# One seed sum moved into a convolution, and two groups of ten sums of the first gate block changed about, in an eight-core transformer layer

## The chip, the cores and the metric

The kernel runs on the 8 cores of one Trainium2 chip. Each core computes one of 8 sequences (2048 tokens of 2048 features) from its first to its last step; the cores exchange nothing. The metric is the device time in microseconds (us) of the slowest core.

## The reference

Each sequence passes three sub-layers: a feed-forward with ternary weights, a recurrent block (RG-LRU) and the same feed-forward again.

```python
x = x + 0.5 * ffn(layernorm(x), W)           # 2048 -> 2048
x = x + attn(layernorm(x), Wl, ..., Wo, bo)
x = x + 0.5 * ffn(layernorm(x), W)

# attn: H = 2560
left = gelu(x @ Wl + bl)
r_in = x @ Wr + br
u = causal_conv4(r_in) + conv_b              # 4 taps, per channel
r = sigmoid(u @ Wa + ba); i = sigmoid(u @ Wi + bi)
log_a = -8 * softplus(-lam) * r
h_t = exp(log_a) * h_(t-1) + sqrt(max(1 - exp(2*log_a), 1e-12)) * (i * u)
y = (left * h) @ Wo + bo
```

The change touches the end of the projections (x @ Wl and x @ Wr) and the start of the gates (u @ Wa and u @ Wi).

## The kernel before

**Engines.** Every engine runs a list written out by hand, in that order; semaphores join the lists. TensorE (PE) multiplies, VectorE (DVE) and ScalarE (ACT) work on the products, SyncE (SP) and GpSimd (POOL) start transfers. A wait blocks everything behind it on its engine.

**Products.** A 2 x 2 block product (two channel tiles of 128, two halves of 1024 tokens) is made from seven products, P1 to P7, in place of eight (Winograd's form of Strassen's method). Its operands are sums of blocks, made by DVE, and the outputs are collected in PSUM: the sum of P6 and a kept copy of P5, written by DVE into the slot of P3, is "the seed", and P7 and P3 wait for it. P4 waits for a further sum, C22 (P7 + kept P5).

**Projections.** `pair_product` (L997) runs 19 pairs of channel tiles, k = 0 to 18, 16 matmuls of 512 columns per product. For the last pair PE's order is P6, P2, P7, P3, P4, behind P4 of pair 17. DVE makes the seed in `seed_pair` (L1703) and C22 in `join_c22` (L1716, or L1719 for a left pair such as 18). Pairs 8 to 17 give r_in, and `convolve(b)` turns tile b into u: two multiply-adds over the tile (L1726), a one-column cast (L1739), a last multiply-add (L1740). Before, DVE runs `convolve(18)`, then in the turn n = 18 of its loop the seed of pair 18, `convolve(19)` and C22 of pair 18.

**Bringing back u.** 13 of the 20 tiles of u lie in memory and are brought back by SP in three groups (`bring_back`, L550; semaphores `u_in[0]` to `u_in[2]`): 5 tiles when P6 of pair 18 is done, 4 when P7 is, 4 when P4 is.

**Gates.** Tile 0 is multiplied directly (`direct_gate`, L1010, 160 matmuls over 20 tiles of u, of which the 13 come last); the eighth, thirteenth and seventeenth tile in its order wait for the three groups. When the third group is there, POOL loads the weights of tile 1 (`wgt`, L682 and L685). Then come 19 blocks, n = 1 to 19, of seven products of 20 matmuls each (`gate_product`, L1075). For n = 1 PE's order is P1, P5, P2, P6, then P1 of n = 2, then P7 of n = 1, P5 of n = 2, P3 and P4 of n = 1. Their right operands over the tokens are made once by DVE: tu1 (for P5) and tu2 (for P6) early, tu4 (for P4, L1829, ten sums), and for P7 the first half of ten u tiles, overwritten by a difference (L1862, ten sums; P1 to P4 of the direct gates must be done reading it: `gt_mm` 4). They count on `g_tu`: 20 for tu1 and tu2, and in the kernel before 40 when both further tens are there. `sum_w(m, i)` (L1816, L1819, L1821, L1824) makes the weight sums `gs` of block m; L1869 is the gates' seed and L1879 their C22. `one_minus`, `drive`, `times_beta` and `scan` (L1771 to L1804) are the recurrence of one tile and half.

Of the kernel before, what the change touches and what calls it, by code (L numbers as in the profile page):

```python
# [12 lines left out]
ALU = mybir.AluOpType  # L13
# [38 lines left out]
NP = 19  # L52
FIRST_R, LAST_R = 8, 17
# [140 lines left out]
def gate_done(n, p):  # L194

    return 4 + GATE.index((n, p)) + 1
# [635 lines left out]
def tensor_program(pe, M, S):  # L832
# [99 lines left out]
    for n, (b, p) in enumerate(PROJ):  # L932
# [8 lines left out]
        for i in range(KD):  # L941
            if n == 1 and i == 8:
                flip_zn(NTL - 1)
            k, c = divmod(i, 8)
# [86 lines left out]
    def gate_product(n, p):  # L1031

        raw = M.wgt[n % 2]
        left, o = {P1: (raw, 2560), P2: (raw, 3840), P4: (raw, 0), P5: (M.gs[0], 0),
                   P6: (M.gs[1], 0), P7: (M.gs[2], 0), P3: (M.gs[3], 0)}[p]
        slot = M.pq[wino_slot(n, p)]
        if p == P1:
            pe.wait_ge(S.wg_in[n % 2], 16 * (n // 2 + 1))
            if n > 2:
                pe.wait_ge(S.g_c21, n - 2)  # L1040
            else:
                pe.wait_ge(S.gt_ev, 1 if n == 1 else 4)
        elif p == P5:
            pe.wait_ge(S.g_sum, 4 * (n - 1) + 1)
            if n > 1:
                pe.wait_ge(S.g_c11, n - 1)
            else:
                pe.wait_ge(S.gt_ev, 2)
                pe.wait_ge(S.g_tu, 16)
        elif p == P2:  # L1050
            pe.wait_ge(S.g_cp, n)
        elif p == P6:
            pe.wait_ge(S.g_sum, 4 * (n - 1) + 2)
            pe.wait_ge(S.g_cp, n)
            if n == 1:
                pe.wait_ge(S.g_tu, 20)
        elif p == P7:
            pe.wait_ge(S.g_sum, 4 * (n - 1) + 3)
            pe.wait_ge(S.g_seed, n)
            if n == 1:  # L1060
                pe.wait_ge(S.g_tu, 40)
        elif p == P3:
            pe.wait_ge(S.g_sum, 4 * (n - 1) + 4)
            pe.wait_ge(S.g_seed, n)
        else:
            pe.wait_ge(S.g_c22, n)
        for c in range(10):
            for q in range(2):
                k = q * 512
                right = {P1: M.u[c][:, 1024 + k:1536 + k], P2: M.u[c + 10][:, 1024 + k:1536 + k],  # L1070
                         P3: M.u[c + 10][:, k:k + 512], P7: M.u[c][:, k:k + 512],
                         P5: M.tu1[c][:, k:k + 512], P6: M.tu2[c][:, k:k + 512],
                         P4: M.tu4[c][:, k:k + 512]}[p]
                fresh = p in (P1, P5)
                mm = pe.matmul(slot[:, k:k + 512], left[:, o + c * 128:o + (c + 1) * 128], right,  # L1075
                               start=(fresh and c == 0), stop=(c == 9), skip_group_check=not fresh)
        mm.then_inc(S.gt_mm, 1)
# [351 lines left out]
def vector_program(v, M, S):  # L1429
# [270 lines left out]
    def seed_pair(k):  # L1700
        v.wait_ge(S.pr_mm, pair_done(k, P6))
        v.wait_ge(S.p_p5, k + 1)
        v.tensor_tensor(M.pr[wino_slot(k + 1, P3)][:], M.pr[wino_slot(k + 1, P6)][:], M.p5[:],  # L1703
                        ALU.add).then_inc(S.p_seed, 1)
# [13 lines left out]
        else:  # L1718
            v.tensor_tensor(M.p5[:], src[:], M.p5[:], ALU.add).then_inc(S.p_c22, 1)  # L1719

    def convolve(b):

        rin, uacc = M.rin[b % 2], M.uacc[b % 2]
        v.wait_ge(S.cv_a, b + 1)
        for d in (3, 2):
            then(v.scalar_tensor_tensor(uacc[:, d:], rin[:, 0:T - d], vcol(VCW, 20 * (3 - d) + b),  # L1726
                                        uacc[:, d:], ALU.mult, ALU.add))
        if b < SPILLED:
            out = M.u[18 + b % 2]
            if b < 2:  # L1730
                for i in range(4):
                    v.wait_ge(S.lf_st[i], 144)
            else:
                v.wait_ge(S.u_st[b % 2], 16 * (b // 2))
        else:
            out = M.u[b]
            if b >= 18:
                v.wait_ge(S.u_st[b % 2], 96 if b % 2 else 112)
        step(v.tensor_copy(out[:, 0:1], uacc[:, 0:1]))  # L1739
        v.scalar_tensor_tensor(out[:, 1:], rin[:, 0:T - 1], vcol(VCW, 40 + b), uacc[:, 1:], ALU.mult,  # L1740
                               ALU.add).then_inc(S.cv_done, 1)
# [9 lines left out]
    turn_sum(3, M.Tz[3], M.Z[1][0], M.Tz[1])  # L1751
    for n in range(NP):
        m = n + 1
        seed_pair(n)
        if m < NP:
            sum_pair(m, 0)
            sum_pair(m, 1)
        if is_right(n - 1):
            convolve(2 * (n - 1 - FIRST_R) + 1)
        join_c22(n)  # L1760
        if m < NP:
            sum_pair(m, 2)
            sum_pair(m, 3)
        for c in W_SUMS[n]:
            sums_w(c)
        if is_right(n):
            convolve(2 * (n - FIRST_R))

    def one_minus(t):
        v.wait_ge(S.g_exp, t + 1)  # L1770
# [55 lines left out]
    lo, hi = half(0), half(1)  # L1826

    def turned_u(out, x, y):
        v.tensor_tensor(out[:], x, y, ALU.subtract).then_inc(S.g_tu, 1)  # L1829

    v.wait_ge(S.pr_mm, pair_done(NP - 1, P4))
    v.wait_ge(S.u_in[0], 80)
    for c in range(6):
        if c == 2:
            v.wait_ge(S.u_in[1], 64)
        turned_u(M.tu1[c], M.u[c][:, lo], M.u[c][:, hi])
    v.wait_ge(S.g_tu, 6)
    for c in range(6):
        turned_u(M.tu2[c], M.u[c + 10][:, lo], M.tu1[c][:])
    v.wait_ge(S.u_in[2], 64)  # L1840
    for c in range(6, 10):
        turned_u(M.tu1[c], M.u[c][:, lo], M.u[c][:, hi])
    v.wait_ge(S.g_tu, 16)
    for c in range(6, 10):
        turned_u(M.tu2[c], M.u[c + 10][:, lo], M.tu1[c][:])
    for i in range(4):
        sum_w(1, i)
    one_minus(0)
    k = drive(0, 0)
    times_beta(0, 0, k)  # L1850
    scan(0, 0)
    v.wait_ge(S.g_tu, 20)
    v.wait_ge(S.lf2_st, 64)
    for c in range(10):
        turned_u(M.tu4[c], M.u[c + 10][:, hi], M.tu2[c][:])
    one_minus(1)
    k = drive(0, 1)
    times_beta(0, 1, k)
    scan(0, 1)
    v.wait_ge(S.gt_mm, 4)  # L1860
    for c in range(10):
        v.tensor_tensor(M.u[c][:, lo], M.u[c + 10][:, lo], M.u[c][:, lo], ALU.subtract).then_inc(S.g_tu, 1)  # L1862
    for n in range(1, KH):
        m = n + 1
        if 1 < n < KH - 1:
            times_beta(n - 1, 1, k)
        v.wait_ge(S.gt_mm, gate_done(n, P6))
        v.wait_ge(S.g_p5, n)
        v.tensor_tensor(M.pq[wino_slot(n, P3)][:], M.pq[wino_slot(n, P6)][:], M.gr[0][:],  # L1869
                        ALU.add).then_inc(S.g_seed, 1)  # L1870
        if n == KH - 1:
            times_beta(n - 1, 1, k)
        if n > 1:
            scan(n - 1, 1)
        if m < KH:
            sum_w(m, 0)
            sum_w(m, 1)
        v.wait_ge(S.gt_mm, gate_done(n, P7))
        v.tensor_tensor(M.gr[0][:], M.pq[wino_slot(n, P7)][:], M.gr[0][:], ALU.add).then_inc(S.g_c22, 1)  # L1879
        if m < KH:  # L1880
            sum_w(m, 2)
        k = drive(n, 1)
        one_minus(2 * n)
        if m < KH:
            sum_w(m, 3)
        j = drive(n, 0)
        times_beta(n, 0, j)
        scan(n, 0)
        one_minus(2 * n + 1)
# [124 lines left out]
```

## Time and profile before

| | |
|---|---|
| three runs | 1916.69, 1920.09, 1920.59 us; median 1920.09 |
| profiled execution, its own time | 1915.9 us |
| span of its slowest core, 7 | 1914.3 us |
| spans of all cores | 1901.0 to 1914.3 us |
| busy on core 7 | PE 1816.1, DVE 1166.0, ACT 795.5, POOL 185.5 us |
| transfers | 296.07 MB, mean 155 GB/s |

The profile is of one execution, in microseconds from the first instruction. A name such as `u` or `wgt` stands for all tiles of that kind. The busy time of PE says how much of the span it had a matmul under way; the end of a matmul is modelled, so that a block of 20 matmuls that reads 4.48 us is followed 4.32 us after its start by the next one.

### The profile page before, as it was taken

The page shows a single profiled execution, that of the slowest core. Times are in us where ns is not written, and L with a number is a line of the kernel's source. Part 1 is how long each engine was busy: PE and PEld are TensorE (multiplying, and loading weights), DVE is VectorE, ACT ScalarE, POOL GpSimd, SP SyncE. Part 2 cuts the span into 40 slices and gives each one's busy share as a digit, 9 for nine tenths or more (in the row PEclk, how much of TensorE's full clock was granted, in tenths as well). Part 3 has the DMA queues.
Part 4 walks back from the last instruction along what each step waited for, and adds up shares of the span by engine and source line. Part 5 has one row for each costly group of instructions (what it writes and reads, how often), then busy time and mean ns, then how long its engine had stood idle before and what let it go on. Part 6 is the DMA issues. An engine that isn't in the chain of part 4 may idle for free.

```text
span 1914.3 us, 23907 instructions; the slowest of 8 cores (1901.0 to 1914.3 us)
## 1 busy us (share of the span) xinstructions
PE 1816.1 (95%) x8582; PEld 830.7 (43%) x8582; DVE 1166.0 (61%) x1352; ACT 795.5 (42%) x734; POOL 185.5 (10%) x320
## 2 busy tenths in 40 slices
PE   0598999999999999999999999999999999999998
PEld 0244444444444444434444444444444444444443
DVE  6665662543337777746665656656666656675554
ACT  4678775222223333334656565665661000001110
POOL 2000101032211111000000000000001000000000
PEclk9999999999999999999999999999999999999999
DMA  9656555479996776766554645445349667657763
GB/s 294 221 146 206 181 167 122 95 154 157 165 147 118 128 133 110 110 191 107 118 110 97 132 80 116 97 94 111 73 151 318 208 186 232 187 154 253 216 180 121
DMA packets 146245, 296.07 MB, mean 155 GB/s; under 512 B 70416, under 2 KB 74640, under 8 KB 133840
## 3 DMA queue, kind: packets, MB, share of 16 engines
q0 software_dynamic: 40160, 193.48, 44.6%
q1 hardware_dynamic: 105968, 101.05, 18.8%
q8 instruction: 70, 1.15, 0.3%
q14 instruction: 47, 0.39, 0.1%
HBM read 250.97 MB, written 113.25 MB: 190 GB/s over the span
## 4 chain that ended last, share of the span: by engine, by line
PE 84%; DMA 7%; DVE 4%; ACT 2%; issue 2%; POOL 1%; another core or an unknown queue 0%; SPq 0%; DVEq 0%; ACTq 0%; POOLq 0%
PE pp L1075 29%; PE pp L997 22%; PE pp L1090 13%; PE pp L884 9%; PE pp L835 9%; DMA wf<-WfT 3%; DMA gatB<-s_g 2%; PE pp L949 1%; DMA u<-s_u 1%; DVE uacc L1726 1%; DMA wr<-s_w 1%; PE pp L904 1%; DMA wgt<-WG 1%; DMA x<-xN 0%; DMA s_x<-x 0%
## 5 line engine op out<-in xcount | busy, mean ns | idle before, releaser
L835 PE MATMUL pp<-wq,xqT 128*128 128x512 fp8e4 x1024 | 226.8, 383 | 3.5 <-ACT wq L1236 2.9
L997 PE MATMUL pp<-tz,ws 128*128 128x512 f16 x912 | 204.9, 381 | 2.7 <-DVE pp L1703 2.7
L1075 PE MATMUL pp<-u,gs 128*128 128x512 bf16 x760 | 170.1, 379 | 2.8 <-DVE pp L1869 2.8
L1075 PE MATMUL pp<-u,wgt 128*128 128x512 bf16 x760 | 170.2, 379 | 0.0
L1075 PE MATMUL pp<-tu,gs 128*128 128x512 bf16 x760 | 170.2, 379 | 0.0
L835 PEld LDWEIGHTS pp<-wq,xqT 128*128 128x128 f16 x1024 | 100.3, 99 | 123.4 <-issue 8.4
L1090 PE MATMUL pp<-wo,gatB 128*128 128x512 bf16 x640 | 138.6, 379 | 1.4 <-DMA gatB<-s_g 1.4
L1090 PE MATMUL pp<-wo,gatA 128*128 128x512 bf16 x640 | 138.6, 379 | 0.0
L997 PEld LDWEIGHTS pp<-tz,ws 128*128 128x128 bf16 x912 | 89.6, 98 | 111.8 <-issue 5.4
L997 PE MATMUL pp<-z,wv 128*128 128x512 f16 x608 | 137.4, 379 | 0.0
L1573 DVE SCALAR_TENSOR_TENSOR z<-pp,tok,z 128x1024 f32<-128x1024 f32 (+1 forms) x57 | 71.9, 1264 | 78.8 <-PE pp L884 78.8
L1726 DVE SCALAR_TENSOR_TENSOR uacc<-rin,vecs,uacc 128x2045 f32<-128x2045 f32 (+1 forms) x40 | 93.9, 2348 | 37.8 <-ACT uacc L1316 35.7
L884 PE MATMUL pp<-wr,S 128*128 128x512 fp8e4 x512 | 113.3, 379 | 1.8 <-DMA wr<-s_w 1.8
L1075 PEld LDWEIGHTS pp<-u,gs 128*128 128x128 bf16 x760 | 74.3, 98 | 92.7 <-issue 3.2
L1075 PEld LDWEIGHTS pp<-u,wgt 128*128 128x128 bf16 x760 | 74.4, 98 | 89.6
L1075 PEld LDWEIGHTS pp<-tu,gs 128*128 128x128 bf16 x760 | 74.1, 98 | 90.1 <-issue 1.2
L1797 DVE TENSOR_TENSOR_SCAN gi<-ga,misc,gi 128x1024 f32<-128x1024 f32 x40 | 93.9, 2347 | 4.0 <-DVE gi L1791 4.0
L1090 PEld LDWEIGHTS pp<-wo,gatB 128*128 128x128 bf16 x640 | 62.6, 98 | 77.2 <-issue 1.9
L1090 PEld LDWEIGHTS pp<-wo,gatA 128*128 128x128 bf16 x640 | 62.6, 98 | 75.5
L1896 DVE TENSOR_TENSOR xs<-pp,xs 128x512 f32<-128x512 f32 x64 | 44.1, 689 | 76.8 <-PE pp L1090 76.7
L997 PEld LDWEIGHTS pp<-z,wv 128*128 128x128 bf16 x608 | 59.5, 98 | 71.7
L1160 ACT ACTIVATE yy<-z,tok,tok 128x2048 f32<-128x2048 f32 x16 | 33.5, 2094 | 136.6 <-DVE xqq L1475 126.3
(175 smaller groups left out, 2500.5 us busy)
## 6 DMA issues: line engine op xcount, KB each, us to landing
wgt<-WG POOLq DMA_DIRECT2D x20, 960.0 KB, 11.7
x<-xN POOLq DMA_DIRECT2D x16, 1024.0 KB, 6.9
wf<-WfT POOLq DMA_DIRECT2D x16, 1024.0 KB, 35.9
s_x<-x POOLq DMA_DIRECT2D x16, 1024.0 KB, 5.5
s_x<-vbo POOLq DMA_DIRECT2D x16, 1024.0 KB, 19.7
xs<-s_x SPq DMA_DIRECT2D x64, 256.0 KB, 4.9
s_x<-xs SPq DMA_DIRECT2D x64, 256.0 KB, 3.5
z<-s_x POOLq DMA_DIRECT2D x16, 1024.0 KB, 6.7
```

The lines of the kernel that those rows point to most:

```text
L835: return pe.matmul(p[:, q * 512:(q + 1) * 512], M.xqT[0][j % len(M.xqT[0])][:, c * 128:(c + 1) * 128], M.wqh[h][c][:, q * 512:(q + 1) * 51 ...
L884: mm = pe.matmul(slot[:, q * 512:(q + 1) * 512], left[:, o + c * 128:o + (c + 1) * 128], M.wr[2 * p + c // 4][:, w:w + 512], start=(fresh ...
L904: t = pe.transpose(M.ptr[3][:, c * 128:(c + 1) * 128], M.zn[:, c * 128:(c + 1) * 128], M.ident[:])
L949: mm = pe.matmul(M.pr[n][:, q * 512:(q + 1) * 512], w, M.Z[k][p][:, o:o + 512], start=(i == 0), stop=(i == KD - 1))
L997: mm = pe.matmul(slot[:, q * 512:(q + 1) * 512], left[:, o + c * 128:o + (c + 1) * 128], right[:, m:m + 512], start=(fresh and c == 0), st ...
L1075: mm = pe.matmul(slot[:, k:k + 512], left[:, o + c * 128:o + (c + 1) * 128], right, start=(fresh and c == 0), stop=(c == 9), skip_group_ch ...
L1090: mm = pe.matmul(M.pq[wo_slot(n)][:, (n % 2) * 512:(n % 2 + 1) * 512], M.gat[tb // 8][c][:, (tb % 8) * 128:(tb % 8 + 1) * 128], w, start=( ...
L1160: a.activation(out=M.y[1][:], in_=M.x[1][j % NX[1]][:], func=AF.Identity, scale=tok(M, NS2, j), bias=tok(M, NB2, j)).then_inc(S.v_done, 1)
L1573: v.scalar_tensor_tensor(out, slot[:, cols], tok(M, SC2, 2 * n + j), out, ALU.mult, ALU.add).then_inc(S.w_ev, 1)
L1726: then(v.scalar_tensor_tensor(uacc[:, d:], rin[:, 0:T - d], vcol(VCW, 20 * (3 - d) + b), uacc[:, d:], ALU.mult, ALU.add))
L1797: v.tensor_tensor_scan(M.gi[kh][:], M.ga[:], M.gi[kh][:], misc(M, HL if kh else ZERO), ALU.mult, ALU.add).then_inc(S.g_scan, 1)
L1896: v.tensor_tensor(M.xs[n % NXS][:], M.pq[wo_slot(n)][:, (n % 2) * 512:(n % 2 + 1) * 512], M.xs[n % NXS][:], ALU.add).then_inc(S.wo_ev, 1)
```

## The change

It has two parts. In the first, the seed of projection pair 18 is made inside `convolve(18)`, after its two first multiply-adds, no longer behind it. In the second, the ten differences that P7 of the first gate block reads are made where the ten tu4 sums stood, between the two halves of tile 0's recurrence; the ten tu4 sums are made in the turn n = 1, behind the seed and two weight sums; P7 then waits for 30 on `g_tu`, and P4 for 40.

```diff
@@ gate_product (TensorE)
         elif p == P7:
             pe.wait_ge(S.g_sum, 4 * (n - 1) + 3)
             pe.wait_ge(S.g_seed, n)
             if n == 1:
-                pe.wait_ge(S.g_tu, 40)
+                pe.wait_ge(S.g_tu, 30)
...
         else:
             pe.wait_ge(S.g_c22, n)
+            if n == 1:
+                pe.wait_ge(S.g_tu, 40)
@@ convolve and its caller (VectorE)
-    def convolve(b):
+    def convolve(b, seeded=None):
...
+        if seeded:
+            seed_pair(seeded)
         step(v.tensor_copy(out[:, 0:1], uacc[:, 0:1]))
...
-        seed_pair(n)
+        if m < NP:
+            seed_pair(n)
...
         if is_right(n):
-            convolve(2 * (n - FIRST_R))
+            convolve(2 * (n - FIRST_R), m if m == NP - 1 else None)
@@ the gates' start (VectorE)
     scan(0, 0)
-    v.wait_ge(S.g_tu, 20)
-    v.wait_ge(S.lf2_st, 64)
+    v.wait_ge(S.gt_mm, 4)
     for c in range(10):
-        turned_u(M.tu4[c], M.u[c + 10][:, hi], M.tu2[c][:])
+        turned_u(M.u[c][:, lo], M.u[c + 10][:, lo], M.u[c][:, lo])
     one_minus(1)
...
     scan(0, 1)
-    v.wait_ge(S.gt_mm, 4)
-    for c in range(10):
-        v.tensor_tensor(M.u[c][:, lo], M.u[c + 10][:, lo], M.u[c][:, lo], ALU.subtract).then_inc(S.g_tu, 1)
     for n in range(1, KH):
...
         if m < KH:
             sum_w(m, 0)
             sum_w(m, 1)
+        if n == 1:
+            v.wait_ge(S.g_tu, 20)
+            v.wait_ge(S.lf2_st, 64)
+            for c in range(10):
+                turned_u(M.tu4[c][:], M.u[c + 10][:, hi], M.tu2[c][:])
```

On VectorE, the end of the projections stands like this before (`uacc_170` is the work tile of `convolve(18)`, `uacc_171` that of `convolve(19)`, the row that writes `pp` the seed of pair 18, the last one C22 of pair 18):

```order
L1726 SCALAR_TENSOR_TENSOR uacc_170<-rin_168,vecs,uacc_170 128x2045
L1726 SCALAR_TENSOR_TENSOR uacc_170<-rin_168,vecs,uacc_170 128x2046
L1739 CAST u_166<-uacc_170 128x1
L1740 SCALAR_TENSOR_TENSOR u_166<-rin_168,vecs,uacc_170 128x2047
L1703 TENSOR_TENSOR pp<-pp,p_139 128x1024
L1726 SCALAR_TENSOR_TENSOR uacc_171<-rin_169,vecs,uacc_171 128x2045
L1726 SCALAR_TENSOR_TENSOR uacc_171<-rin_169,vecs,uacc_171 128x2046
L1739 CAST u_167<-uacc_171 128x1
L1740 SCALAR_TENSOR_TENSOR u_167<-rin_169,vecs,uacc_171 128x2047
L1719 TENSOR_TENSOR p_139<-pp,p_139 128x1024
```

and like this in the changed kernel, whose lines carry other numbers:

```order
L1728 SCALAR_TENSOR_TENSOR uacc_170<-rin_168,vecs,uacc_170 128x2045
L1728 SCALAR_TENSOR_TENSOR uacc_170<-rin_168,vecs,uacc_170 128x2046
L1705 TENSOR_TENSOR pp<-pp,p_139 128x1024
L1743 CAST u_166<-uacc_170 128x1
L1744 SCALAR_TENSOR_TENSOR u_166<-rin_168,vecs,uacc_170 128x2047
L1728 SCALAR_TENSOR_TENSOR uacc_171<-rin_169,vecs,uacc_171 128x2045
L1728 SCALAR_TENSOR_TENSOR uacc_171<-rin_169,vecs,uacc_171 128x2046
L1743 CAST u_167<-uacc_171 128x1
L1744 SCALAR_TENSOR_TENSOR u_167<-rin_169,vecs,uacc_171 128x2047
L1721 TENSOR_TENSOR p_139<-pp,p_139 128x1024
```

The seed has passed two instructions; between it and C22 stand now six instructions where four stood, and C22 has the same ones ahead of it as before.

On VectorE at the gates' start, from the end of tile 0's first half to C22 of block 1, before (`u_148` to `u_157` are the tiles that P7 reads, `tu_0_204` to `tu_9_213` are tu4; of each ten the first stands here):

```order
L1804 TENSOR_TENSOR lg_218<-gi_225,lg_218 128x1024
L1829 TENSOR_TENSOR tu_0_204<-u_158,tu_0_194 128x1024
...
L1771 TENSOR_SCALAR ge<-ge 128x1024
...
L1804 TENSOR_TENSOR lg_219<-gi_226,lg_219 128x1024
L1862 TENSOR_TENSOR u_148<-u_158,u_148 128x1024
...
L1869 TENSOR_TENSOR pp<-pp,gr_223 128x1024
L1816 TENSOR_TENSOR gs_214<-wgt_172 128x1280
L1819 TENSOR_TENSOR gs_215<-gs_214,wgt_172 128x1280
L1879 TENSOR_TENSOR gr_223<-pp,gr_223 128x1024
```

and in the changed kernel:

```order
L1809 TENSOR_TENSOR lg_218<-gi_225,lg_218 128x1024
L1834 TENSOR_TENSOR u_148<-u_158,u_148 128x1024
...
L1776 TENSOR_SCALAR ge<-ge 128x1024
...
L1809 TENSOR_TENSOR lg_219<-gi_226,lg_219 128x1024
L1870 TENSOR_TENSOR pp<-pp,gr_223 128x1024
L1821 TENSOR_TENSOR gs_214<-wgt_172 128x1280
L1824 TENSOR_TENSOR gs_215<-gs_214,wgt_172 128x1280
L1834 TENSOR_TENSOR tu_0_204<-u_158,tu_0_194 128x1024
...
L1885 TENSOR_TENSOR gr_223<-pp,gr_223 128x1024
```

Ahead of the gates' seed stand ten instructions fewer, and ahead of C22 as many as before. The order on the other engines is unchanged.

## Rows read from the trace of the kernel before

**Rows 1.** The page, busy time: us (share of the span) and instructions.
```profile
PE 1816.1 (95%) x8582; PEld 830.7 (43%) x8582; DVE 1166.0 (61%) x1352; ACT 795.5 (42%) x734; POOL 185.5 (10%) x320
```

**Rows 2.** Spans of the cores and mean granted TensorE clock: the three slowest.
```profile
core 1: 1912.8 us, clock 0.997
...
core 3: 1911.8 us, clock 0.996
...
core 7: 1914.3 us, clock 0.996
```

**Rows 3.** TensorE's wait for u, core 7: us in total, times, longest.
```profile
PE pp L1010 <- DMA u<-s_u: 4.1, 2, 2.5
```

**Rows 4.** Timeline of PE, core 7: start, us, what, [idle before <- releaser].
```profile
798.55 3.62 PE L997 MATMUL pp<-z,wv 128*128 128x512 f16 x16
804.89 5.30 PE L997 MATMUL pp<-tz,ws 128*128 128x512 f16 x16 [2.73 <-DVE pp L1703]
...
813.48 3.62 PE L997 MATMUL pp<-tz,w 128*128 128x512 f16 x16
816.94 10.52 PE L1010 MATMUL pp<-u,wgt 128*128 128x512 bf16 x48
829.07 3.61 PE L1010 MATMUL pp<-u,wgt 128*128 128x512 bf16 x16 [1.61 <-DMA u<-s_u]
835.22 22.57 PE L1010 MATMUL pp<-u,wgt 128*128 128x512 bf16 x96 [2.53 <-DMA u<-s_u]
...
870.57 4.48 PE L1075 MATMUL pp<-tu,gs 128*128 128x512 bf16 x20
874.89 4.48 PE L1075 MATMUL pp<-u,wgt 128*128 128x512 bf16 x20
882.12 4.48 PE L1075 MATMUL pp<-u,gs 128*128 128x512 bf16 x20 [2.76 <-DVE pp L1869]
```

**Rows 5.** Timeline of DVE, core 7, end of the projections and first use of u.
```profile
796.22 4.80 DVE L1726 SCALAR_TENSOR_TENSOR uacc<-rin,vecs,uacc 128x2045 f32<-128x2045 f32 x2 [3.54 <-ACT uacc L1316]
801.19 0.16 DVE L1739 CAST u<-uacc 128x1 bf16<-128x1 f32 x1 [0.17 <-DVE uacc L1726]
...
803.52 1.23 DVE L1703 TENSOR_TENSOR pp<-pp,p 128x1024 f32<-128x1024 f32 x1
...
811.95 1.22 DVE L1719 TENSOR_TENSOR p<-pp,p 128x1024 f32<-128x1024 f32 x1
820.22 1.29 DVE L1829 TENSOR_TENSOR tu<-u 128x1024 bf16<-128x1024 bf16 x2 [7.06 <-DMA u<-s_u]
```

**Rows 6.** Transfers and clock, core 7, 2 us stretches: busy per engine, PEclk, DMA share, GB/s.
```profile
806.00:808.00 2.00, 2.00 (x6) 0.75 (x5) 1.90 (x2) 0.00 (x0) 0.00 (x0) 0.50 1.08 152
...
810.00:812.00 2.00, 2.00 (x11) 0.91 (x10) 2.00 (x2) 0.00 (x0) 0.00 (x0) 1.00 0.57 188
```

**Rows 7.** Timeline of DVE, core 7, first gate block.
```profile
860.33 6.10 DVE L1829 TENSOR_TENSOR tu<-u,tu 128x1024 bf16<-128x1024 bf16 x10
...
874.63 6.10 DVE L1862 TENSOR_TENSOR u<-u,u 128x1024 bf16<-128x1024 bf16 x10
880.65 1.22 DVE L1869 TENSOR_TENSOR pp<-pp,gr 128x1024 f32<-128x1024 f32 x1
...
886.71 1.22 DVE L1879 TENSOR_TENSOR gr<-pp,gr 128x1024 f32<-128x1024 f32 x1 [3.18 <-PE pp L1075]
```

**Rows 8.** Transfer started by POOL between 858 and 859, core 7: us to landing.
```profile
wgt<-WG POOLq DMA_DIRECT2D x1, 320.0 KB, 13.7
```

**Rows 9.** The same two places of PE's timeline on core 1.
```profile
811.65 3.61 PE L997 MATMUL pp<-tz,w 128*128 128x512 f16 x16 [1.35 <-DVE p L1719]
...
879.60 6.16 PE L1075 MATMUL pp<-u,gs 128*128 128x512 bf16 x20 [3.90 <-DVE pp L1869]
```

**Rows 10.** P7 of the first gate block in PE's timeline on core 3.
```profile
880.82 4.48 PE L1075 MATMUL pp<-u,gs 128*128 128x512 bf16 x20 [2.19 <-DVE pp L1869]
```

**Rows 11.** Transfers into `u`, core 7, 795 to 860: landing time after issue.
```profile
DMA to landing us min/median/max: 12.2/15.2/18.7
```

More of the change, by code:

```diff
@@ L1828, in turned_u @@
     def turned_u(out, x, y):
-        v.tensor_tensor(out[:], x, y, ALU.subtract).then_inc(S.g_tu, 1)
+        v.tensor_tensor(out, x, y, ALU.subtract).then_inc(S.g_tu, 1)
     v.wait_ge(S.pr_mm, pair_done(NP - 1, P4))
@@ L1835, in vector_program @@
             v.wait_ge(S.u_in[1], 64)
-        turned_u(M.tu1[c], M.u[c][:, lo], M.u[c][:, hi])
+        turned_u(M.tu1[c][:], M.u[c][:, lo], M.u[c][:, hi])
     v.wait_ge(S.g_tu, 6)
     for c in range(6):
-        turned_u(M.tu2[c], M.u[c + 10][:, lo], M.tu1[c][:])
+        turned_u(M.tu2[c][:], M.u[c + 10][:, lo], M.tu1[c][:])
     v.wait_ge(S.u_in[2], 64)
     for c in range(6, 10):
-        turned_u(M.tu1[c], M.u[c][:, lo], M.u[c][:, hi])
+        turned_u(M.tu1[c][:], M.u[c][:, lo], M.u[c][:, hi])
     v.wait_ge(S.g_tu, 16)
     for c in range(6, 10):
-        turned_u(M.tu2[c], M.u[c + 10][:, lo], M.tu1[c][:])
+        turned_u(M.tu2[c][:], M.u[c + 10][:, lo], M.tu1[c][:])
     for i in range(4):
```

## The prediction, on record before the changed kernel ran

> **What bounds the kernel now.** I read the busy times first: PE has a matmul under way for 1816.1 us, 95% of the span [rows 1], so only what shortens PE's idle time or its slow stretches can show. Next the spans of the cores: core 7 ends last, cores 1 and 3 are 1.5 and 2.5 us shorter [rows 2], so a change counts by what it gives on these three. Then the list of PE's waits and PE's timeline at the two edited places. At the end of the projections P7 of pair 18 waits 2.73 us for the seed, and its 16 matmuls then take 5.30 us, 1.68 more than the 3.62 of the same block before it [rows 4]. In that stretch the granted clock is 0.50, TensorE's 1.2 GHz level in place of 2.4 [rows 6]. Behind it PE waits 4.1 us in two pieces for the tiles of u that come back from memory [rows 3], up to 835.22 [rows 4]. In the gates' first block P7 waits 2.76 us for the gates' seed [rows 4]. That one is 2.19 us on core 3 and 3.90 on core 1 [rows 9, 10].
>
> **Part one, the seed of pair 18.** PE's block P2 starts at 798.55; a block of 16 is passed in 3.46 us, so P7 could start at 802.01, while it starts at 804.89 [rows 4]. The seed may be made as soon as P6 is done, which is when P2 starts, give or take its last matmul. Before, it stands at 803.52, behind the last multiply-add of the convolution [rows 5]. Now it takes the place of the one-column cast at 801.19, ends after 1.23 us at 802.42, and with the 0.14 us that PE took after it before (804.75 to 804.89), P7 starts at 802.56: 2.33 us earlier, and with a wait of 0.55 us instead of 2.88, perhaps at full clock, which would give 1.68 us more.
>
> But P4 waits for C22, and C22 on DVE has the same instructions ahead of it as before: it begins at 811.95 [rows 5] whichever way the seed is placed. It ends at 813.17, so P4 starts at 813.31 at the earliest. Before it started at 813.48 [rows 4]. P7 and P3 now end at 802.56 + 2 x 3.46 = 809.48, and PE idles 3.8 us ahead of P4. So the wait moves from P7 to P4 and the gain on PE is 0.17 us. Core 1 shows that this wait is there already: P7 did not run slow on it, and P4 waited 1.35 us for L1719 [rows 9], so its gain is nothing.
>
> Even the 0.17 us is not kept. The direct gates' first 48 matmuls take 10.4 us from 816.77 and are through at 827.1, and PE waits there for the second group of u tiles until 829.07, then for the third until 835.22 [rows 4]. If the longer idle ahead of P4 brings the low clock on, P4 takes 1.68 us more, the 48 end at 828.8, and the waits for u still hide it.
>
> What can reach 835.22 is the transfers. The second group is released by P7's end, which now comes 4.0 us earlier on core 7; the third by P4's, which does not move. In that stretch the transfer engines are busy without a break (share 1.08), with one dip (0.57 from 810 to 812) [rows 6]; tiles released earlier only queue longer behind the first group. I bound the gain from below by nothing and from above by the dip, 0.43 x 2 = 0.86 us, and take nothing, since the first group was still under way in the dip (DVE waited for it until 820.22 [rows 5]), so that work was queued and the dip has another cause.
>
> **Part two, the gates' first block.** On DVE the ten sums for P7 stand from 874.63 to 880.65, 6.02 us, and the seed behind them until 881.87; PE's P7 starts at 882.12 [rows 4, 7]. Now these ten take the place of the ten tu4 sums, which are as long (6.10 and 6.10), at 860.33 [rows 7]. The direct gates, which read the same halves, are through some 3 us before: the gates' first block of PE starts three blocks of 4.32 us ahead of 870.57, at 857.61 [rows 4]. So the new wait there is passed at once, and the recurrence of tile 0 behind it keeps its times up to 874.63.
>
> Then the seed: P6 is done when the block behind it starts, 874.89 [rows 4], so the seed runs from about 875.0 to 876.2. P7's natural start is 874.89 + 4.32 = 879.21. It is reached with 3 us to spare, and P7 starts 882.12 - 879.21 = 2.91 us earlier (the view says 2.76, since it counts from the modelled end). On core 3 it is 2.19 + 0.15 = 2.34. On core 1 it is 3.90 + 0.15, and its P7 block took 6.16 us in place of 4.48, so 5.73 in all [rows 9, 10].
>
> What comes later now are the ten tu4 sums. Two weight sums (1.66 us, from the seed's end at 881.87 to the 3.18 us idle before 886.71 [rows 7]) go ahead, then the ten, 6.0: 876.2 + 1.7 + 6.0 = 883.9. C22 of the block needs P7's end, 879.21 + 4.32 = 883.5 and a little, so it starts some 0.3 us late at most, which nobody on PE feels: P4 comes three blocks after P7, at 892.2, with tu4 ready at 883.9 and C22 at 885.1. The cover is 7 us. The weight sums need the second piece of the next weights: issued before 859 and 13.7 us under way [rows 8], it is there by 872.7, ahead of 876.2. Behind C22 ACT and DVE follow PE, as in each later block, and are 2 to 3 us earlier like PE.
>
> **The sum** on core 7: 0 for part one, -2.9 for part two. Later waits for transfers are released by PE's progress, so they move along. Core 7 would span 1911.4, core 3 1911.8 - 2.3 = 1909.5, core 1 1907.1; 7 stays the last. The profiled execution's 1915.9 becomes 1913.0. The median of the three runs is 4.2 us over it, and I take the same difference from it: 1920.09 - 2.9 = 1917.2, that is 0.15% less. A measurement of this kernel can tell 0.2%, 3.8 us, from no change; this gain lies below.
>
> **The rivals.**
> - The removed wait was dearer in the runs that count. Two facts stand for it: the medians are 4 us over the profile, and core 1 lost 5.73 us at this place, not 2.9. The low clock came there right behind an idle spell, and did not come behind 2.76 us on core 7 [rows 4, 9]. If the slowest core of the usual run is one like core 1, the time is 1914.4. The Trainium skill (TensorE: Matmul & The Clock Gate, section on the HAM clock gate) has the low clock as the resting state and activity as what lifts it; by that rule a removed idle spell takes its slow matmuls with it, and the trace agrees on core 1, though not at each spell. Against it: core 1 was not the slowest even with that loss.
> - Part one pays too, through the transfers: 0.86 us more, 1916.3. For it speaks only the dip; against it the queue that is never empty.
> - Part two doesn't do what it says: something else keeps P7 of the first block as late as before. Ahead of the seed now stand only P6 and the recurrence of tile 0, both ready 3 us before P7 needs it, and the weight sums, which wait for a transfer, stand behind it. Only a recurrence that came 3 us later would do it, and its rows move nowhere. It would give 1920.1.
> - On the other side: the third group of u lands later. The tiles released early by P7 now share the engines with everything of the first group, and the three groups land otherwise. The landing at 835.22 sets PE, the weights of tile 1 and DVE behind them, one for one. Transfers into u took 12.2 to 18.7 us, median 15.2 [rows 11]; those of the third group were issued from 817.2 to some 819 and landed at 835.2, so about 16.2 for the last. At 18.7 they would be 2.5 us later and leave 1919.7. It decides from 2.9 us on, and makes the kernel slower by over 0.2% only from 6.7.
> - Low clock in P4 from the 3.8 us idle: 1.68 us on PE, hidden by the waits for u as shown; if half of it came through, 1918.0.
>
> **How the numbers follow.** The forecast has 0.62, the dearer wait 0.15, the gain through the transfers 0.08, no effect 0.04, the later landing or a low clock that comes through 0.11. The range reaches down to 1913.5 (5.73 and 0.86 together) and up to 1920.5 (the later landing, 1919.7, and 0.8 of the clock), and leaves out little more than 1 in 10. Faster by over 0.2%, below 1916.2, takes most of the dear case, half of the transfer case, and a quarter of the forecast, as the three runs before lie up to 3.9 us apart: 0.33. Slower by over 0.2% has 0.05, within 0.2% the rest, 0.62.
>
> **What would show it.** PE waits about 0.5 us for the seed L1705 at P7 of pair 18 and 3 to 4 us for L1721 at P4; C22 keeps its distance to the convolutions. The wait for L1870 is gone from PE's list, P7's predecessor and P7 start 4.32 us apart, and P4 of the first block waits for nothing. The last wait for u ends at the same time after P6 of pair 18. I am wrong if P4 of pair 18 starts more than 0.5 us earlier, if the third group lands over 1 us earlier or later, or if a new wait of PE stands in the gates' first two blocks.

## The result: 0.17% faster, and the profile after

The changed kernel takes 1916.2 us (median of 23 executions) where the kernel before takes 1918.7 on the same chips (23 executions): ratio 0.9983, 95% interval 0.9975 to 0.9991. Forecast was 1917.2 against 1920.1, a ratio of 0.9985. In 5 of the changed kernel's 23 executions the cores of one die or both ran at a lower granted clock and took up to 2240 us; the ratios here and below leave such executions out, and without them its median is 1915.6 us, 3.1 under that of before.

The profiled execution of the changed kernel has a longer span than that of the kernel before. First the head of the page, then the spans of the three slowest cores with their mean granted clock:

```profile
span 1918.1 us, 23908 instructions; the slowest of 8 cores (1899.6 to 1918.1 us)
```
```profile
core 1: 1912.3 us, clock 0.995
...
core 5: 1918.1 us, clock 0.993
...
core 7: 1909.9 us, clock 0.995
```

This is not the change's doing. Core 5 waited 8.5 us for a transfer in the first feed-forward (`xqT<-xq`), ahead of every edited place, and its P6 of pair 18 starts at 805.40, where the latest of before starts at 795.10. So the places of the change are to be compared from P6 of pair 18 on, core by core. Core 7 answers to [rows 4]; PE's timeline:

```profile
800.91 3.62 PE L997 MATMUL pp<-z,wv 128*128 128x512 f16 x16
805.07 3.61 PE L997 MATMUL pp<-tz,ws 128*128 128x512 f16 x16 [0.55 <-DVE pp L1705]
808.52 3.62 PE L997 MATMUL pp<-z,ws 128*128 128x512 f16 x16
815.82 5.29 PE L997 MATMUL pp<-tz,w 128*128 128x512 f16 x16 [3.68 <-DVE p L1721]
820.94 13.98 PE L1010 MATMUL pp<-u,wgt 128*128 128x512 bf16 x64
836.62 20.88 PE L1010 MATMUL pp<-u,wgt 128*128 128x512 bf16 x96 [1.70 <-DMA u<-s_u]
...
874.61 4.48 PE L1077 MATMUL pp<-u,wgt 128*128 128x512 bf16 x20
878.92 4.48 PE L1077 MATMUL pp<-u,gs 128*128 128x512 bf16 x20
```

P7 of pair 18 waits 0.55 us in place of 2.73, and P4 waits 3.68 us for C22: it starts 18.36 us after P6, where it started 18.38 after it before. P7 of the first gate block follows its predecessor after 4.31 us, without a wait. DVE's timeline on the same core, answering to [rows 5, 7]:

```profile
803.69 1.23 DVE L1705 TENSOR_TENSOR pp<-pp,p 128x1024 f32<-128x1024 f32 x1 [0.31 <-DVE uacc L1728]
...
814.46 1.22 DVE L1721 TENSOR_TENSOR p<-pp,p 128x1024 f32<-128x1024 f32 x1
...
860.18 6.10 DVE L1834 TENSOR_TENSOR u<-u,u 128x1024 bf16<-128x1024 bf16 x10
...
874.95 1.23 DVE L1870 TENSOR_TENSOR pp<-pp,gr 128x1024 f32<-128x1024 f32 x1 [0.38 <-PE pp L1077]
...
877.75 6.10 DVE L1834 TENSOR_TENSOR tu<-u,tu 128x1024 bf16<-128x1024 bf16 x10
883.77 1.22 DVE L1885 TENSOR_TENSOR gr<-pp,gr 128x1024 f32<-128x1024 f32 x1
```

The gates' seed now waits for P6, not P7 for the seed. It ends at 876.18, 2.7 us ahead of P7.

P4's 5.29 us stands in the prediction as a possibility only. On all 8 cores the block took 4.91 to 5.30 us. On core 5 it was not hidden:

```profile
823.76 5.12 PE L997 MATMUL pp<-tz,w 128*128 128x512 f16 x16 [3.67 <-DVE p L1721]
828.71 34.70 PE L1010 MATMUL pp<-u,wgt 128*128 128x512 bf16 x160
```

and the 2 us stretches of that core show why it is long (columns as in [rows 6]):

```profile
824.00:826.00 2.00, 2.00 (x6) 0.76 (x5) 0.00 (x0) 1.86 (x2) 0.00 (x0) 0.50 1.00 310
...
828.00:830.00 2.00, 2.00 (x11) 0.88 (x9) 0.95 (x2) 1.03 (x1) 0.00 (x0) 1.00 1.03 424
```

The clock was granted at 0.50 (1.2 GHz) behind the idle spell. All 160 matmuls of the direct gates then ran in one piece: on cores 4, 5 and 6 PE waited for u no more, so nothing was there to swallow the slow block. There the third group had landed 34.8 to 37.3 us after P6, where on the same cores of before it took 37.8 to 39.9. This is the scatter of executions and not the change: e2 below has the kernel before's code up to here, and its third group landed after 34.6 us on one core and after 40.0 on another.

### The profile page after: what moved, and what is told of

Read it like the earlier page. It is cut to its first block, busy times and chain, and to the rows that moved or that the text cites. A ratio compares the mean times of both kernels' runs of the same rounds, so it can differ in the third digit from the quotient of the medians.

```text
span 1918.1 us, 23908 instructions; the slowest of 8 cores (1899.6 to 1918.1 us)
## 1 busy us (share of the span) xinstructions
PE 1818.2 (95%) x8582; PEld 831.4 (43%) x8582; DVE 1166.6 (61%) x1352; ACT 795.5 (41%) x734; POOL 185.1 (10%) x320
## 4 chain that ended last, share of the span: by engine, by line
PE 88%; DMA 7%; DVE 3%; issue 1%; ACT 1%; POOL 1%; another core or an unknown queue 0%; DVEq 0%; POOLq 0%; ACTq 0%; SPq 0%
PE pp L1077 30%; PE pp L997 22%; PE pp L1092 13%; PE pp L884 10%; PE pp L835 9%; DMA wf<-WfT 3%; PE pp L1010 2%; DMA gatB<-s_g 2%; PE pp L949 1%; DMA xqT<-xq 1%; DVE uacc L1728 1%; DMA s_x<-x 1%; PE pp L904 1%; DMA x<-xN 0%; ACT wq L1238 0%
## 5 line engine op out<-in xcount | busy, mean ns | idle before, releaser
L997 PEld LDWEIGHTS pp<-tz,ws 128*128 128x128 bf16 x912 | 89.2, 98 | 108.4 <-issue 1.0
L1728 DVE SCALAR_TENSOR_TENSOR uacc<-rin,vecs,uacc 128x2045 f32<-128x2045 f32 (+1 forms) x40 | 93.9, 2348 | 37.8 <-ACT uacc L1318 35.7
L1092 PEld LDWEIGHTS pp<-wo,gatA 128*128 128x128 bf16 x640 | 62.6, 98 | 75.5
L997 PEld LDWEIGHTS pp<-z,wv 128*128 128x128 bf16 x608 | 59.5, 98 | 71.7
```

The costliest lines, as they stand in the source:

```text
L997: mm = pe.matmul(slot[:, q * 512:(q + 1) * 512], left[:, o + c * 128:o + (c + 1) * 128], right[:, m:m + 512], start=(fresh and c == 0), st ...
L1092: mm = pe.matmul(M.pq[wo_slot(n)][:, (n % 2) * 512:(n % 2 + 1) * 512], M.gat[tb // 8][c][:, (tb % 8) * 128:(tb % 8 + 1) * 128], w, start=( ...
```

## The experiments

Two stretches tell the places of the change apart, each worked out from PE's timeline on the 8 cores of a kernel's profile: A from the start of P6 of pair 18 to the start of the gates' first block, B from there to the start of the product behind P7 (six blocks of 4.32 us, 25.90 us, if nothing waits). vbo is a vector that POOL adds to the intermediate x in memory, by one transfer for each tile; the last of these is what "vbo later" moves.

| kernel | A: mean (range) | B: mean (range) | A+B | ratio to before, 95% interval |
|---|---|---|---|---|
| before | 60.7 (57.9 to 62.5) | 28.6 (26.6 to 31.6) | 89.3 | 1 |
| changed | 59.8 (57.9 to 63.7) | 25.9 | 85.7 | 0.9983 [0.9975, 0.9991] |
| e1: part one alone | 59.5 (58.0 to 61.0) | 30.0 (27.9 to 32.3) | 89.5 | 1.0004 [0.9995, 1.0013] |
| e2: part two alone | 58.8 (56.3 to 61.9) | 25.9 | 84.7 | 0.9986 [0.9977, 0.9995] |
| e3: changed + C22 first | 60.1 (57.3 to 62.6) | 25.9 | 86.0 | 0.9988 [0.9979, 0.9997] |
| e4: changed + vbo later | 58.2 (57.7 to 59.2) | 25.9 | 84.1 | 0.9974 [0.9962, 0.9986] |
| e5: e4 + C22 first | 54.5 | 25.9 | 80.5 | 0.9954 [0.9936, 0.9972] |
| e6: e2 + vbo later | 56.3 (56.2 to 56.4) | 26.0 | 82.3 | 0.9966 [0.9955, 0.9977] |
| e7: e4 + C22 inside | 54.1 | 25.9 | 80.0 | 0.9957 [0.9942, 0.9971] |
| e8: tu4 ahead of the seed | 59.3 (58.0 to 61.3) | 29.9 (28.1 to 31.9) | 89.2 | 0.9992 [0.9981, 1.0002] |
| e9: e7, vbo later still | 54.1 | 25.9 | 80.0 | 0.9955 [0.9939, 0.9971] |
| e10: e9 + tu4 in idle time | 54.1 | 25.9 | 80.0 | 0.9955 [0.9941, 0.9970] |
| e11: before + tu4 in idle time | 60.4 (57.2 to 62.6) | 25.9 | 86.3 | 0.9985 [0.9974, 0.9996] |

The intervals of neighbours overlap; where two of them are set against each other below, it is by the stretches. The ratios of e5, e9, e7 and e10 rest on only 3, 4, 5 and 5 executions.

How far A scatters by itself is shown by kernels with the same code in it. Without part one these are before, e2 and e11 (60.7, 58.8, 60.4), with it the changed kernel, e1 and e8 (59.8, 59.5, 59.3). So a difference of 1 or 2 us between two of these means says nothing, and the two groups, 60.0 and 59.5 over 24 cores each, can't be told apart. B scatters only where something waits in it.

### Which part gave it: e1 and e2

e1 is the kernel before with the first part of the diff (the seed inside `convolve(18)`), e2 the kernel before with the second (the gates' sums and the waits of P7 and P4).

> Part one alone: the seed of pair 18 inside the convolution, the gates' start as before. My theory: P7 of pair 18 waits 0.5 us in place of 2.7, P4 waits 3.7 us for C22, its 16 matmuls take about 5 us at the low clock, and the waits for u take all of it up, so that the time is that of before, within 0.1% (ratio 1.000). Rival one, part one pays through the transfers released by P7: the third group lands about 1 us earlier after the end of P6, ratio 0.9995 or less. Rival two, part one costs: on a core that does not wait for u the low clock in P4 comes through, about 1.5 us, ratio 1.0005 to 1.001. In PE's list the wait for the gates' seed L1869 must be there again, 2 to 4 us on slow cores, in every theory.

> Part two alone: the gates' ten sums for P7 early, the seed of pair 18 behind the whole convolution as before. My theory: all of the gain, about 3 us, ratio 0.9985; no wait for the gates' seed; P7 of pair 18 waits 2.7 us again. Rival one (part one pays too): this gains less than both parts do. Rival two (part one costs): this gains as much as both parts or up to 1.5 us more, ratio 0.998 or less.

e1 gives nothing that can be told from zero and e2 all of the gain. Core 6 of e2, P7 of pair 18 and then P7 of the first gate block:

```profile
802.99 3.61 PE L997 MATMUL pp<-tz,ws 128*128 128x512 f16 x16 [2.73 <-DVE pp L1705]
...
875.64 4.48 PE L1077 MATMUL pp<-u,gs 128*128 128x512 bf16 x20
```

Core 5 of e1 has both places in one timeline:

```profile
809.54 5.00 PE L997 MATMUL pp<-tz,w 128*128 128x512 f16 x16 [3.67 <-DVE p L1719]
...
829.91 20.88 PE L1010 MATMUL pp<-u,wgt 128*128 128x512 bf16 x96 [1.56 <-DMA u<-s_u]
...
876.32 6.16 PE L1075 MATMUL pp<-u,gs 128*128 128x512 bf16 x20 [3.95 <-DVE pp L1872]
```

The wait for the gates' seed is back at 3.95 us, with a slow block behind it, as on core 1 of before [rows 9]; a slow block stood there on 4 of 8 cores of e1 and on 2 of 8 of before, and on none where the wait was gone. Part one's own worth can't be read from these two times; e4 and e6 show it.

### What held P7 of the gates up: e8

```diff
     scan(0, 1)
+    v.wait_ge(S.g_tu, 20)
+    v.wait_ge(S.lf2_st, 64)
+    for c in range(10):
+        turned_u(M.tu4[c][:], M.u[c + 10][:, hi], M.tu2[c][:])
     for n in range(1, KH):
...
-        if n == 1:
-            ...
-                turned_u(M.tu4[c][:], M.u[c + 10][:, hi], M.tu2[c][:])
```

> The changed kernel, but the ten tu4 sums of the gates ahead of the seed again (behind the recurrence of tile 0), while the ten sums for P7 stay early and P7 still waits for 30 on their semaphore. It asks whether P7 was held up by its operands or by the seed behind both tens. My theory, the seed: P7 of the first block waits 2 to 4 us for L1870 on the slow cores as in the kernel before, and the gain is gone, ratio to before 1.000. Rival, the operands: no wait, ratio 0.998. The wait in the list tells it even where the times do not.

P7 had its operands early here, and waits all the same, 2.1 to 4.2 us. On core 0, DVE and then PE:

```profile
872.38 6.10 DVE L1834 TENSOR_TENSOR tu<-u,tu 128x1024 bf16<-128x1024 bf16 x10
878.40 1.22 DVE L1874 TENSOR_TENSOR pp<-pp,gr 128x1024 f32<-128x1024 f32 x1
```
```profile
879.87 4.48 PE L1077 MATMUL pp<-u,gs 128*128 128x512 bf16 x20 [3.07 <-DVE pp L1874]
```

So it is the seed's place in DVE's queue that counted, not which ten sums stood ahead of it. The interval of e8's ratio, 0.9981 to 1.0002, leaves both readings of the time open; the wait does not.

### Whether the landing of u follows its release: e3 and e4

e3 lets DVE make C22 of pair 18 ahead of `convolve(19)`:

```diff
+        if n == NP - 1:
+            join_c22(n)
         if is_right(n - 1):
             convolve(2 * (n - 1 - FIRST_R) + 1)
-        join_c22(n)
+        if n < NP - 1:
+            join_c22(n)
```

> Both parts, and C22 of pair 18 ahead of convolve(19) too. The wait of P4 then goes: P7 ends some 3.5 us after its start, C22 follows within 1.4 us, P4 starts without a wait, about 3.8 us earlier than in the changed kernel, and at full clock. The direct gates then wait some 1 to 2 us for the end of convolve(19), which is 1.2 us later. The third group of u is released about 4 us earlier. If the transfer engines are what sets its landing (my theory, the queue is never empty), it lands at the same time after P6, and the time is that of the changed kernel within 1 us (ratio to before 0.998). If the landing follows the release (rival), it lands up to 4 us earlier and the ratio is 0.996 to 0.997.

P4 starts 14.5 us after P6 without a wait, on every core, where it was 18.4. Core 4:

```profile
806.66 3.62 PE L997 MATMUL pp<-tz,w 128*128 128x512 f16 x16
812.36 10.30 PE L1010 MATMUL pp<-u,wgt 128*128 128x512 bf16 x47 [2.08 <-DVE u L1744]
824.77 5.30 PE L1010 MATMUL pp<-u,wgt 128*128 128x512 bf16 x15 [2.10 <-DMA u<-s_u]
832.35 22.57 PE L1010 MATMUL pp<-u,wgt 128*128 128x512 bf16 x94 [2.28 <-DMA u<-s_u]
```

The third group, released 3.8 us (and a slow block) earlier, is there 40.2 us after P6. Over the 8 cores the mean is 38.5 us (36.6 to 40.2), against 38.2 in the changed kernel and 39.0 before (each from the first use that waited for it, PE's or DVE's). All that PE gained it waited away again.

What held it up, as e4 then confirms, can be seen in the trace of before. The last vbo transfer is issued at 790.03 on core 7 and lands 22.6 us later, at 812.6; the transfers for u share the engines with it until then. Its row, and the stretch from 830 to 832 (columns as in [rows 6]), long behind its landing:

```profile
s_x<-vbo POOLq DMA_DIRECT2D x1, 1024.0 KB, 22.6
```
```profile
830.00:832.00 2.00, 2.00 (x11) 0.92 (x10) 1.90 (x4) 0.00 (x0) 0.00 (x0) 1.00 1.07 424
```

The same kernel that moved 152 GB/s at a share of 1.08 while vbo was under way moves 424 at 1.07 without it. The scatter of A comes from there too: over the 56 cores of the seven kernels with vbo in its first place, the third group landed after 34.6 to 38.1 us where vbo had landed by 13 us after P6, and after 38.7 to 41.2 where it landed at 17 or later.

e4 leaves PE and DVE alone and takes that transfer out of the way:

```diff
-        if n >= 3:
+        if 3 <= n < NP - 1:
             add_bo(n - 3)
...
     load_wy(1)
     load_wx(1)
+    add_bo(NTL - 1)
```

> Both parts, and the last transfer that adds vbo into the intermediate x (1024 KB, from POOL, under way while the first group of u is) issued behind the weights of gate tile 1, no longer ahead of the u groups. My theory, that the waits for u are set by what the transfer engines carry: the groups land 4 to 8 us earlier after P6 of pair 18, bounded by the release of the third by P4 plus about 12 us; PE's waits for u shrink from 2 to 4 us to under 1, and the time falls by 2 to 4 us against the changed kernel (ratio to before 0.996 to 0.997). Since nothing then hides P4's wait and slow matmuls, these 5 us show in full. Rival, that landing is set by the release alone: no change of the waits, ratio 0.998.

The third group is there 34.0 us after P6 in the mean (32.3 to 35.5), 4.2 us earlier, and PE waits for u on no core. Core 7, transfers (columns as in [rows 6]) and landing times of the tiles of u, against [rows 11]:

```profile
806.00:808.00 2.00, 0.00 (x0) 0.00 (x0) 2.00 (x2) 0.00 (x0) 0.00 (x0) 1.00 1.03 410
```
```profile
DMA to landing us min/median/max: 5.0/7.6/19.2
```

The transfer engines are as busy as before (1.03 against 1.08), but carry 410 GB/s in place of 152. What makes the vbo transfer so costly (that it adds in memory, or where it reads from) no run separates. PE's timeline there:

```profile
809.63 4.97 PE L998 MATMUL pp<-tz,w 128*128 128x512 f16 x16 [3.67 <-DVE p L1722]
814.44 34.70 PE L1011 MATMUL pp<-u,wgt 128*128 128x512 bf16 x160
848.97 4.48 PE L1078 MATMUL pp<-u,wgt 128*128 128x512 bf16 x20
```

P4's wait and slow block now stand open, and the time stays short of the expected 0.996 to 0.997.

The release is not without effect once vbo is out of the way. In e5 below the third group is issued 18.2 us after P6, in e4 23.9 after it, and lands 31.5 and 33.9 us after P6 in the mean.

### Part one without its cover: e6

e6 is e2 with the two edits of e4 to the vbo transfer.

> Part two with the vbo transfer later, and no part one: the seed of pair 18 behind the whole convolution. It asks what part one is worth where no wait for u covers it. My theory, that part one moves the wait to P4 and makes it one long wait with slow matmuls behind it: here P7 waits 2.7 us, P4 1.35 or nothing, and the gates' first block starts 56.3 to 56.5 us after P6 on every core, 1.3 to 2.7 us earlier than with part one (57.7 to 59.2). Ratio to before 0.9965 to 0.998, 0.0005 to 0.001 below its counterpart with part one. Rival: the two are alike in that distance, and part one is neutral in itself.

A is 56.2 to 56.4 us on every core, against 57.7 to 59.2 in e4. So part one, with nothing to cover it, costs 1.8 us in the mean. Core 3 of e6, one of the five whose P7 ran at the low clock:

```profile
803.02 5.30 PE L998 MATMUL pp<-tz,ws 128*128 128x512 f16 x16 [2.72 <-DVE pp L1706]
...
811.61 3.62 PE L998 MATMUL pp<-tz,w 128*128 128x512 f16 x16
815.06 34.70 PE L1011 MATMUL pp<-u,wgt 128*128 128x512 bf16 x160
```

The slow block at P7 costs next to nothing here (0.17 us), since P4 would have waited for C22 anyway: either P7 is slow or P4 waits 1.35 us. With part one the one long wait stands directly ahead of P4, and so does the slow block behind it, which then comes on top. In time the two kernels are 0.9974 and 0.9966, which points the same way but does not decide it.

### Both late sums early: e5, e7

e5 is e4 with e3's edit; e7 is e4 with C22 made inside `convolve(19)`, where part one puts the seed in `convolve(18)`:

```diff
         if seeded:
             seed_pair(seeded)
+        if joined:
+            join_c22(joined)
         step(v.tensor_copy(out[:, 0:1], uacc[:, 0:1]))
...
-            convolve(2 * (n - 1 - FIRST_R) + 1)
-        join_c22(n)
+            convolve(2 * (n - 1 - FIRST_R) + 1, None, n if n == NP - 1 else None)
+        if n < NP - 1:
+            join_c22(n)
```

> The changed kernel with the vbo transfer later and with C22 of pair 18 ahead of convolve(19). My theory: with the transfers no longer in the way, what DVE gives PE counts. P4 starts 14.5 us after P6 at full clock, the direct gates 20.0 us after it (they wait 1.9 us for the end of convolve(19)), and the waits for u stay under 1 us on most cores, so that the gates' first block starts 54.6 to 55.5 us after P6, against 57.7 to 59.2 with the vbo transfer later alone and 57.9 to 63.7 in the changed kernel. Ratio to before 0.996 to 0.997. Rival: released 4 us earlier, the third group is late again by the time its transfer takes, and PE waits 2 to 3 us for it; block start as with the vbo transfer later alone, ratio 0.9975.

> As the kernel with both moves of C22 and vbo, but C22 of pair 18 inside convolve(19), after its two first multiply-adds, as the seed is inside convolve(18). My theory: P4 waits 1.4 to 1.5 us (short enough to stay at full clock, as the waits of 1.35 us did), starts 16.0 us after P6, and the direct gates start 19.4 us after it without a wait, 0.6 us before those with C22 ahead of the whole convolution. Gates' first block 54.0 to 54.9 us after P6, ratio to before 0.996 to 0.997. Rival: a wait for u eats the difference.

A is 54.5 us on all cores of e5 and 54.1 on all of e7, within 0.1 us of what was worked out, and the ratios are a little under the expected 0.996 to 0.997. The early seed is worth something at last, since C22 no longer takes it back. e7's core 6 also shows a new wait, in the second block:

```profile
813.84 3.61 PE L998 MATMUL pp<-tz,w 128*128 128x512 f16 x16 [1.43 <-DVE p L1722]
...
851.82 4.48 PE L1078 MATMUL pp<-u,wgt 128*128 128x512 bf16 x20
...
892.36 4.48 PE L1078 MATMUL pp<-u,wgt 128*128 128x512 bf16 x19 [1.52 <-ACT pp L1370]
```

It is P2 of block 2, waiting for ScalarE's copy. On e6 it was 1.2 to 2.1 us on four cores. It needs no moved vbo transfer: on core 5 of e2 it was 0.25 us, and on cores 2 and 6 of e3, whose gates are those of the changed kernel, 0.73 and 0.29. Core 2 of e3:

```profile
888.21 4.48 PE L1077 MATMUL pp<-u,wgt 128*128 128x512 bf16 x19 [0.73 <-ACT pp L1369]
```

### The new wait: e9 and e10; tu4 in idle time alone: e11

e9 is e7 with `add_bo(NTL - 1)` in POOL's loop ahead of the weights of tile 18. e10 adds this, and e11 makes the same move in the kernel before:

```diff
+    v.wait_ge(S.g_tu, 20)
+    v.wait_ge(S.lf2_st, 64)
+    for c in range(10):
+        turned_u(M.tu4[c][:], M.u[c + 10][:, hi], M.tu2[c][:])
     for i in range(4):
         sum_w(1, i)
```

> As the kernel with C22 inside convolve(19), but the vbo transfer goes out later still, ahead of the weights of gate tile 18, where few transfers are due. It asks where the new wait of PE in the gates (up to 2.1 us for ScalarE's copy L1370, in the second block, on four cores of two kernels) comes from. Theory one, the vbo transfer behind the weights of tile 1 delays what the recurrence reads: the wait goes, and the ratio falls by 0.001 to 0.995. Theory two, which the timelines speak for: C22 of the first gate block is late behind the ten tu4 sums, ScalarE's chain and its copy are late behind C22, and PE waits 1 to 2 us on the slow cores as before; ratio 0.9955, as without this edit.

> The same, and the ten tu4 sums in the 6 to 11 us for which DVE waits for the weights of tile 1, ahead of the first weight sums; P7 and P4 then both find their operands early. Theory two: nothing stands between the gates' seed and C22 but two weight sums, PE's wait for the copy L1370 is gone on all cores, and the ratio is 0.0005 to 0.001 under the kernel without this edit (0.995). Theory one: the wait for the copy was the transfer's, and this changes nothing beyond what that kernel has. If the ten sums don't fit into DVE's idle time, the first weight sums are late and P5 or P7 waits.

> The kernel before with one edit: the ten tu4 sums ahead of the first weight sums, in DVE's idle time; all else, the ten sums for P7 ahead of the seed among it, as before. My theory: DVE reaches the seed 6 us earlier, as in part two, so that the wait for L1869 is gone and the gain is that of part two alone (ratio 0.9986), with C22 of the first block not held up by ten sums. Rival: the idle time is too short on some cores (tu4 also waits for the last left tiles to be stored), the weight sums are late, and P5 of the first block waits; ratio 0.999 or more.

The wait for the copy is gone on all cores of e9 and e10. With vbo behind the weights of tile 1 (e4 to e7) it stood on 11 of 32 cores, with vbo in its first place and part two (changed, e2, e3) on 3 of 24, there 0.73 us at most. So theory one was right that the transfer brings it on, and theory two that it does so through C22; the time, though, did not fall (0.9955 against 0.9957 in e7). DVE on core 6 of e7, then of e9:

```profile
845.33 0.82 DVE L1825 TENSOR_TENSOR gs<-wgt 128x1280 bf16<-128x1280 bf16 x1 [11.02 <-DMA wgt<-WG]
...
880.12 1.23 DVE L1889 TENSOR_TENSOR gr<-pp,gr 128x1024 f32<-128x1024 f32 x1
```
```profile
841.16 0.82 DVE L1826 TENSOR_TENSOR gs<-wgt 128x1280 bf16<-128x1280 bf16 x1 [7.45 <-DMA wgt<-WG]
...
878.50 1.22 DVE L1890 TENSOR_TENSOR gr<-pp,gr 128x1024 f32<-128x1024 f32 x1
```

The weights of tile 1 wait beside the vbo transfer, the weight sums start later, and C22, last in the row behind the ten tu4 sums, starts 6.72 us after P7 in e7 (873.40) and 4.84 in e9 (873.66). 6.72 makes PE wait 1.52 us, so C22 may start up to 5.2 us after P7; all 14 waits for the copy in the profiles give 5.2 by this subtraction. In the changed kernel C22 starts 4.85 us after P7 (883.77 and 878.92), and 5.02 on core 2. The margin is 0.35 us, and 0.2 on core 2. Between C22 and the copy ScalarE has six further operations over a tile and two loads of its tables, on core 6 of e7 from 881.44 on:

```profile
881.44 1.15 ACT L1394 ACTIVATE gr<-gr,vecs 128x1024 f32<-128x1024 f32 x1 [7.56 <-DVE gr L1889]
...
891.20 1.01 ACT L1370 ACTIVATE pp<-pp 128x1024 f32<-128x1024 f32 x1
```

In e10 the ten sums fit into DVE's idle time, and C22 waits for P7. Core 3:

```profile
831.11 6.11 DVE L1837 TENSOR_TENSOR tu<-u,tu 128x1024 bf16<-128x1024 bf16 x10 [0.17 <-DVE tu L1837]
839.00 0.83 DVE L1824 TENSOR_TENSOR gs<-wgt 128x1280 bf16<-128x1280 bf16 x1 [1.78 <-DMA wgt<-WG]
...
875.81 1.23 DVE L1887 TENSOR_TENSOR gr<-pp,gr 128x1024 f32<-128x1024 f32 x1 [5.68 <-PE pp L1077]
```

That gains margin and no time over e9, as the wait was gone already. e11 gives what part two gives (0.9985, B 25.9 on every core) by moving only one ten. Its seed is done 0.4 to 1.2 us ahead of P7, where part two leaves 2.7, but C22 waits for P7 alone.

e5, e7, e9 and e10 are the fastest kernels tried, at 0.9954 to 0.9957 of before, and their intervals end (0.9970 to 0.9972) below where that of the changed kernel begins (0.9975). A + B fell by 9.3 us from before to e7, and the time by 0.43%, some 8 us. What follows the stretch, up to the end, is 1026.8 to 1028.6 us in the mean of the cores of these four, against 1025.6 before: waits for `wr` of up to 3.6 us and for `gatB` of up to 3.8 stand in their lists. That this part grew is not shown, since it is 1027.8 us in e1 as well, with waits of up to 2.8 and 4.0 us and the code of before in it.

## Why the prediction was right, and where a step of it was off

- **Part one gives nothing, since C22 keeps its place.** Right: P7's wait is 0.55 us (forecast 0.55), P4's 3.7 (3.8), and C22's instructions ahead are unchanged. The 0.17 us forecast for P4 on core 7 came out as 0.02. e1's ratio of 1.0004 (0.9995 to 1.0013) can't be told from no change.
- **The waits for u hide the rest.** Right on five cores and off on three, among them the slowest, core 5: there was no wait for u, and P4's slow block came through. The rival "low clock in P4" priced it at 1.68 us, the block took 1.3 to 1.7 more than at full clock, and e6 against e4 puts part one's cost without cover at 1.8 us. What failed is taking the u waits of [rows 4] as standing on every core and in every execution. That it did not show in the time is partly luck: on the same three cores u landed early, and A was 57.9 to 58.2 us against 60.4 to 61.0 before.
- **The transfers are set by what the engines carry, not by their release.** Right with vbo under way: e3's release 4 us earlier left the landing where it was (38.5 us after P6, against 38.2), and e4's lighter queue moved it by 4.2 us. Without vbo the release counts in part, 2.4 us of 5.7 (e5 against e4). The prediction's own sign, a third group that lands over 1 us earlier or later, was met on seven of the eight cores one by one, by up to 4.3 us earlier and 2.0 later; it was too narrow for the scatter of executions, and in the mean the landing moved by 0.8 us. The busy share of 1.08, read there as a full queue, did not say how little it carried.
- **Part two removes P7's wait.** Right, with 2.7 us to spare (forecast 3). B fell from a mean of 28.6 to 25.9 us, 2.7 us, with the seed's place as the cause (e8, and e11 from the other side). The low clock that followed the wait on two cores went with it. The Trainium skill (TensorE: Matmul & The Clock Gate, section on the HAM clock gate) has activity as what lifts the clock. The traces agree as far as slow blocks begin behind idle spells alone in these stretches: 0 of 8 behind a P7 that did not wait, 2 to 4 of 8 behind waits of 0.5 to 4.8 us, 8 of 8 behind P4's 3.7 us here. One exception shows that it is no certainty: on core 2 of e8, P4 took 3.61 us behind the same wait.
- **C22 and tu4 have a cover of 7 us.** This step failed. I took P4 of the block as the one who waits for C22. The first is P2 of the next block, through six operations and two table loads of ScalarE, and then its copy (L1369, in later kernels L1370), and it left 0.35 us (0.2 on core 2), not 7. It held on the 8 cores of the changed kernel's profile and gave way, by 0.25 to 0.73 us, on single cores of e2 and e3, and by up to 2.1 in e4 to e7. So that no new wait stood in the gates' first two blocks is luck in good part.
- **The sum**, 2.9 us, against 0.17% of 1918.7, 3.3 us, measured; its interval is 1.7 to 4.8 us, so it bears out the size and not the tenths. The mean of A + B fell by 3.6 us. Of this B's 2.7 is part two; A's 1.0 lies within its scatter.

## What to carry to other kernels

Moving one late sum ahead helps only as far as the next sum in the same queue lets it; look at what the consumer waits for next, and whether the idle time it then collects stands in one piece ahead of a block, where it can bring the low clock on (P4's 3.67 us did on 31 of 32 cores). An amount of cover is the distance to the first consumer over all engines, not to the one that the program names beside it. And where transfers are late, look at what else is in flight: one accumulating transfer that nobody waited for held up 13 that PE waited for.

## What the runs showed of the hardware

- The transfer engines' busy share doesn't say what they carry. With the vbo transfer in flight (it adds in memory) they moved 152 GB/s at a share of 1.08 [rows 6]; without it, with tiles of u and of `left` in flight, 410 GB/s at 1.03 (e4), and the median tile of u landed after 7.6 us, not 15.2 [rows 11]. In the kernel before itself it is 424 GB/s at 1.07 once the transfer has landed.
- At pair 18, P4's waits of 1.35 to 1.43 us were never followed by a slow block (before, e2, e6, e7, e9 to e11). P7's of 2.7 us were on some cores (3 of 8 before, 4 in e2, 5 in e6 and e11), and P4's of 3.67 us on 31 of 32 (the changed kernel, e1, e4, e8), where the block took 4.91 to 6.48 us in place of 3.62.
